# Cross-attention with a quantised feed-forward block: layer-norm tiles turned by DMA instead of by TensorE, earlier context load, new instruction orders

## The edit

Tiles of LN1 from batch 2 on and all tiles of LN2 are split into high and low parts as they stand (`xn_parts`), and one DMA transpose on SyncE's queue puts both parts of a tile into `xt`. The factor that ScalarE and VectorE applied is put into the variance. TensorE's 12 and 16 transposes for them, their places in PSUM and the waits that guarded these go away. Only the tiles of batches 0 and 1 are still turned by TensorE. The first piece of the context is loaded first from ScalarE's queue, ahead of the first two batches of x; the gains move to SyncE's queue; Wv, the third piece of Wk and Wq's last piece are issued earlier there. All engines' orders are new, those of the first steps and those in the loop; of the orders the beginning and TensorE's loop are shown.

```diff
-        xt_hi = sb("xt_hi", [P, KD, B * T], F16)
-        xt_lo = sb("xt_lo", [P, KD, B * T], F16)
+        xt = sb("xt", [P, 2, KD, B * T], F16)
+        xt_hi, xt_lo = xt[:, 0, :, :], xt[:, 1, :, :]
...
+        xn_parts = sb("xn_parts", [P, 2, 2, KD, P], F16)
...
-        def turn_view(s):
-
-            b = S_BANK[(s - 1) % 2] if s < NS else R_BANK
-            return b[:, 0:256].rearrange("p (k t) -> p k t", k=KD)
-
-        def ln_view(n):
-            if n == 0:
-                return U_BANK[:, :].rearrange("p (k t) -> p k t", k=KD), slice(0, 2 * T)
-            return turn_view(n + 1), slice(T * (n + 1), T * (n + 2))
-
-        def ln2_view(b):
-            return turn_view(NG * b + 10)
+        def ln_view():
+            return U_BANK[:, :].rearrange("p (k t) -> p k t", k=KD)
+
+        def ln_tile(b):
+            return xn1[:, DIM * b:DIM * b + DIM].rearrange("p (k f) -> p k f", k=KD)
+
+        def ln2_view():
+            return xn2[:, :].rearrange("p (f two) -> p two f", two=2)
...
             load_wk(1)
-            load_ct(0, 2)
+            load_wk(2)
             load_wq(0)
-            load_wk(2)
+            load_gain(0)
             load_wq(1)
             load_wk(3)
+            load_gain(1)
+            load_x()
             load_wq(2)
-            load_x()
             load_wo(0)
+            load_wv()
+            load_wq(3)
             turn_ctx(0, 0, 2)
-            load_wv()
             turn_ctx(1, 0, 2)
-            load_wq(3)
             load_ct(2, B)
...
+            def turn_ln(b):
+                sp.wait_ge(ln_lo, b)
+                sp.dma_start_transpose(
+                    xt[:, :, :, T * b:T * b + T].rearrange("p w k t -> p (w k) t"),
+                    xn_parts[:, b % 2, :, :, :].rearrange("p w k f -> p (w k f)")).then_inc(ln_landed[b % 2], 16)
+
+            def turn_ln2(b):
+                sp.wait_ge(ln2_lo, b + 1)
+                sp.dma_start_transpose(
+                    xt[:, :, :, T * b:T * b + T].rearrange("p w k t -> p (w k) t"),
+                    xn_parts[:, b % 2, :, :, :].rearrange("p w k f -> p (w k f)")).then_inc(ln2_landed[b % 2], 16)
...
             for t in range(DMA_KEYS, NS):
                 turn_keys(t)
+                if t - 4 < B:
+                    turn_ln(t - 4)
                 if t % 2 == 0 and (t - DMA_KEYS) // 2 + 1 < CH:
                     load_codes((t - DMA_KEYS) // 2 + 1)
                 if t % 3 == 0 and t // 3 - 2 < CH:
                     load_scales(t // 3 - 2)
+                if t % NG == 1 and t >= 13:
+                    turn_ln2((t - 13) // NG)
+            for b in range((NS - 14) // NG + 1, B):
+                turn_ln2(b)
...
+            act.dma_start(ct_f[:, 0:2 * T], ctx_t[:, 0:2 * T]).then_inc(w_in["ct_a"], 16)
             act.dma_start(x_sb[:, 0:2, :], x.rearrange("(b t) n -> t b n", t=T)[:, 0:2, :]).then_inc(x_in[0], 16)
-            act.dma_start(gains[:, 0:1], gq).then_inc(gains_in, 16)
-            act.dma_start(gains[:, 1:2], gk).then_inc(gains_in, 16)
...
             def ln_high(n):
-                act.wait_ge(ln_turned, n + 1)
-                src, t = ln_view(n)
-                nc.scalar.activation(xt_hi[:, :, t], src, ACT.Copy, scale=S_X).then_inc(ln_hi, 1)
+                if n == 0:
+                    act.wait_ge(ln_turned, 1)
+                    nc.scalar.activation(xt_hi[:, :, 0:2 * T], ln_view(), ACT.Copy, scale=S_X).then_inc(ln_hi, 1)
+                else:
+                    b = n + 1
+                    act.wait_ge(ln_norm, b + 1)
+                    need(act, ln_landed[b % 2], 16 * (b // 2 - 1))
+                    nc.scalar.activation(xn_parts[:, b % 2, 0, :, :], ln_tile(b), ACT.Copy).then_inc(ln_hi, 1)
...
             def ln2_high(b):
-                act.wait_ge(ln2_turned, b + 1)
-                nc.scalar.activation(xt_hi[:, :, T * b:T * b + T], ln2_view(b), ACT.Copy,
-                                     scale=S_X).then_inc(ln2_hi, 1)
+                act.wait_ge(ln2_norm, b + 1)
+                if b < 2:
+                    act.wait_ge(ln_landed[b % 2], 16 * (B // 2 - 1))
+                else:
+                    act.wait_ge(ln2_landed[b % 2], 16 * (b // 2))
+                nc.scalar.activation(xn_parts[:, b % 2, 0, :, :], ln2_view(), ACT.Copy).then_inc(ln2_hi, 1)
...
+            split("ct_a")
             split("wk0")
             split("wk1")
-            split("ct_a")
+            square_keys(0)
+            split("wk2")
             split("wq0")
...
             def ln_variances(n):
                 a, b = LN_PARTS[n]
                 dve.wait_ge(ln_mean, n + 1)
-                nc.vector.tensor_scalar(var_eps[:, a:b], mean_var[:, a:b, 1], EPS, None, ALU.add).then_inc(ln_var, 1)
+                nc.vector.tensor_scalar(var_eps[:, a:b], mean_var[:, a:b, 1], EPS, S_X ** -2 if n else 1.0,
+                                        ALU.add, ALU.mult).then_inc(ln_var, 1)
...
             def ln_low(n):
                 dve.wait_ge(ln_hi, n + 1)
-                src, t = ln_view(n)
-                nc.vector.scalar_tensor_tensor(out=xt_lo[:, :, t], in0=src, scalar=S_X, in1=xt_hi[:, :, t],
-                                               op0=ALU.mult, op1=ALU.subtract).then_inc(ln_lo, 1)
+                if n == 0:
+                    nc.vector.scalar_tensor_tensor(out=xt_lo[:, :, 0:2 * T], in0=ln_view(), scalar=S_X,
+                                                   in1=xt_hi[:, :, 0:2 * T], op0=ALU.mult,
+                                                   op1=ALU.subtract).then_inc(ln_lo, 1)
+                else:
+                    b = n + 1
+                    nc.vector.tensor_tensor(xn_parts[:, b % 2, 1, :, :], ln_tile(b), xn_parts[:, b % 2, 0, :, :],
+                                            ALU.subtract).then_inc(ln_lo, 1)
 
...
             def ln2_low(b):
                 dve.wait_ge(ln2_hi, b + 1)
-                cols = slice(T * b, T * b + T)
-                nc.vector.scalar_tensor_tensor(out=xt_lo[:, :, cols], in0=ln2_view(b), scalar=S_X,
-                                               in1=xt_hi[:, :, cols], op0=ALU.mult,
-                                               op1=ALU.subtract).then_inc(ln2_lo, 1)
+                nc.vector.tensor_tensor(xn_parts[:, b % 2, 1, :, :], ln2_view(), xn_parts[:, b % 2, 0, :, :],
+                                        ALU.subtract).then_inc(ln2_lo, 1)
...
+            split("ct_a")
+            split("wk0")
             ln_moments(0)
             ln_means(0)
-            gain()
-            split("wk0")
             ln_variances(0)
             split("wk1")
-            split("ct_a")
+            sum_keys(0)
             ln_norm_tile(0)
             ln_norm_tile(1)
+            split("wk2")
             split("wq0")
-            sum_keys(0)
             ln_low(0)
...
             def ln_turn(n):
-                dst, t = ln_view(n)
-                tiles = range(t.start // T, t.stop // T)
-                pe.wait_ge(ln_norm, tiles[-1] + 1)
-                if n:
-                    pe.wait_ge(exps, n + 1)
+                pe.wait_ge(ln_norm, 2)
                 for k in range(KD):
-                    for j, b in enumerate(tiles):
-                        ins = nc.tensor.transpose(dst[:, k, T * j:T * j + T],
+                    for b in range(2):
+                        ins = nc.tensor.transpose(ln_view()[:, k, T * b:T * b + T],
                                                   xn1[:, DIM * b + P * k:DIM * b + P * k + P], ident[:, :])
                 ins.then_inc(ln_turned, 1)
...
-            def ln2_turn(b):
-                pe.wait_ge(ln2_norm, b + 1)
-                need(pe, ln2_lo, b)
-                if b < B - 2:
-                    pe.wait_ge(exps, NG * b + 10)
-                else:
-                    pe.wait_ge(neg_topped, NS)
-                for k in range(KD):
-                    ins = nc.tensor.transpose(ln2_view(b)[:, k, :],
-                                              xn2[:, :].rearrange("p (f two) -> p two f", two=2)[:, k, :],
-                                              ident[:, :])
-                ins.then_inc(ln2_turned, 1)
-
...
-                if ln_slot(t - 1):
-                    pe.wait_ge(ln_lo, ln_slot(t - 1) + 1)
-                if batch_end(t - 8):
-                    pe.wait_ge(ln2_lo, (t - 8) // NG + 1)
...
                 if g == 0:
-                    pe.wait_ge(ln_lo, max(b, 1))
+                    if b < 2:
+                        pe.wait_ge(ln_lo, 1)
+                    else:
...
                 if u == 0:
-                    pe.wait_ge(ln2_lo, B // 2)
+                    for par in range(2):
+                        pe.wait_ge(ln2_landed[par], 16 * (B // 4))
...
             for s in range(LEAD, LAST):
+                if valid(s + 2):
+                    project_keys(s + 2)
+                if valid(s):
+                    score(s)
+                if valid(s):
+                    sum_queries(s)
+                if valid(s + 1):
```

(286 more changed lines are left out.)

168 lines of the change are left out of this document (64 added, 104 removed).

## The computation

```python
# x: (8, 128, 256), context: (8, 128, 128); 16 heads of 128; MLP 2048
x = x + attention(layernorm(x), context, Wq, Wk, Wv, Wo, gq, gk)
#   q, k: projected, then RMS-normalised in each head; softmax(q k^T / sqrt(128)) v, then Wo
x = x + ffn(layernorm(x), gate, up, down)   # 4-bit codes with a scale for every 32 values
#   ffn = (gelu_tanh(x @ gate^T) * (x @ up^T)) @ down^T
```

## Where the time went without the edit

| what | value |
|---|---|
| median of 3 runs | 332.51 us (331.99 to 333.02) |
| profiled execution, its own time | 333.49 us |
| its span in the trace | 331.7 us |
| busy in the span: PE, DVE, ACT, POOL | 313.2, 258.8, 226.4, 217.9 us |
| busy from 100 to 140 us: PE, DVE, ACT, POOL | 39.51, 37.08, 37.81, 36.22 us |
| busy from 15 to 20 us: PE, DVE, ACT, POOL | 2.90, 4.54, 4.64, 4.25 us |
| granted TensorE clock | 1.00 throughout |

### Its profile

The page is one execution under the profiler, slowest core; times in us unless marked ns, Lnnn a source line. Parts: engine busy times, 40 slices in busy tenths (PEclk is TensorE's granted clock), DMA queues, the critical chain, the costliest instruction groups (busy, mean ns, idle before and its releaser), DMA issues.

```text
span 331.7 us, 8216 instructions
## 1 busy us (share of the span) xinstructions
PE 313.2 (94%) x2968; PEld 227.2 (68%) x2968; DVE 258.8 (78%) x542; ACT 226.4 (68%) x557; POOL 217.9 (66%) x203
## 2 busy tenths in 40 slices
PE   0779999999999999999999999999999999999995
PEld 0468777878787878787878866565555566655554
DVE  2899999999999988999989887873578458733343
ACT  3879999999999999999999984243433244233221
POOL 1398999878879899888897994685055708540000
PEclk9999999999999999999999999999999999999999
DMA  7992057472745271515151400000000000000011
GB/s 200 361 310 98 2 53 184 102 144 50 154 87 122 74 159 34 114 34 114 35 112 34 65 2 0 3 1 0 2 0 2 0 0 2 0 2 1 0 65 63
DMA packets 39543, 23.07 MB, mean 70 GB/s; under 512 B 31440, under 2 KB 35664, under 8 KB 39376
## 3 DMA queue, kind: packets, MB, share of 16 engines
q1 hardware_dynamic: 38944, 22.29, 28.3%
q10 hardware_dynamic: 560, 0.26, 0.3%
HBM read 14.16 MB, written 1.05 MB: 46 GB/s over the span
## 4 chain that ended last, share of the span: by engine, by line
PE 47%; DVE 21%; POOL 14%; issue 9%; DMA 4%; SPq 2%; ACT 1%; DVEq 0%; ACTq 0%; POOLq 0%
PE bank L1216 14%; PE bank L1218 14%; PE bank L1217 14%; POOL roots L458 8%; DVE q_ring L893 4%; DVE bank L871 4%; DVE pt_ring L886 3%; DVE squares L901 3%; PE bank L1240 2%; DMA stage<-wv_t 2%; POOL ffn L487 2%; POOL xn L470 2%; SPq L339 2%; DMA gains<-gk 2%; POOL pn L436 1%
## 5 line engine op out<-in xcount | busy, mean ns | idle before, releaser
L604 ACT ACTIVATE prob<-bank,neg_top,roots 128x128 f32<-128x128 f32 x128 | 57.2, 471 | 0.0
L487 POOL TENSOR_TENSOR ffn<-stage,sc_hi 128x512 f16<-128x512 f16 (+1 forms) x30 | 32.5, 1103 | 36.9 <-DVE stage L964 36.9
L656 ACT ACTIVATE prob<-bank 128x512 f32<-128x512 f32 x32 | 19.1, 597 | 52.8 <-PE bank L1218 52.8
L458 POOL TENSOR_TENSOR roots<-squares,mhalf 128x8 f32<-128x8 f32 x23 | 43.3, 1881 | 15.7 <-DVE squares L916 14.5
L986 DVE SCALAR_TENSOR_TENSOR bank<-bank,prob 128x512 f32<-128x512 f32 x32 | 22.3, 697 | 35.3 <-ACT prob L656 35.2
L1216 PE MATMUL bank<-xt_hi,ffn 128*128 128x512 f16 x128 | 48.5, 379 | 0.0
L1217 PE MATMUL bank<-xt_lo,ffn 128*128 128x512 f16 x128 | 48.5, 379 | 0.0
L1218 PE MATMUL bank<-xt_hi,ffn 128*128 128x512 f16 x128 | 48.5, 379 | 0.0
L1216 PE MATMUL bank<-xt_hi,wq_hi 128*128 128x128 f16 x256 | 44.5, 219 | 0.7 <-DVE q_ring L893 0.4
L1217 PE MATMUL bank<-xt_lo,wq_hi 128*128 128x128 f16 x256 | 44.5, 219 | 0.0
L1218 PE MATMUL bank<-xt_hi,wq_lo 128*128 128x128 f16 x256 | 44.5, 219 | 0.0
(11 more groups left out here) (113 smaller groups left out, 967.3 us busy)
## 6 DMA issues: line engine op xcount, KB each, us to landing
stage<-packed SPq DMA_DIRECT2D x8, 384.0 KB, 3.7
stage<-scales SPq DMA_DIRECT2D x64, 48.0 KB, 2.3
stage<-wq SPq DMA_DIRECT2D x4, 512.0 KB, 8.3
stage<-wo SPq DMA_DIRECT2D x2, 1024.0 KB, 11.8
stage<-wk SPq DMA_DIRECT2D x4, 256.0 KB, 6.0
stage<-wv_t SPq DMA_DIRECT2D x1, 1024.0 KB, 7.5
out<-x_sb SPq DMA_DIRECT2D x8, 128.0 KB, 1.8
x_sb<-x SPq DMA_DIRECT2D x1, 768.0 KB, 11.5
```

Source lines behind the costliest of these rows:

```text
L458: nc.gpsimd.tensor_tensor(roots[:, n % 4, :, :].rearrange("p w h -> p (w h)"), squares[:, n % 4, :, :].rearrange("p w h -> p (w h)"), mhal ...
L487: ins = nc.gpsimd.tensor_tensor(dst[:, :, k], mags[:, :, k], sc[:, k].unsqueeze(1).broadcast_to([P, 2, b - a]), ALU.mult)
L604: ins = nc.scalar.activation(prob[:, t % 2, h], S_BANK[t % 2][:, h], ACT.Exp, scale=query_part(roots, t)[:, i:i + 1], bias=neg_top[:, t % ...
L656: nc.scalar.activation(prob[:, u % 2, :], bank[GATE[u % 2]][:, :], ACT.Gelu_apprx_tanh, scale=1.0 / (S_F * S_X)).then_inc(gelued, 1)
```

## On the chip

Run time went up by 2.3%.

| | before | changed |
|---|---|---|
| median | 332.65 us (4 runs, 331.99 to 333.02) | 340.49 us (4 runs, 339.60 to 341.02) |
| ratio | 1 | 1.0228, 95% interval 1.0214 to 1.0242 |
| span of the profiled execution | 331.7 us | 339.1 us |

A forecast was written before the change was run, and what follows sets the result against it. The prediction took the filled kernel to be bound by TensorE first, busy 39.51 of 40 us, ScalarE and VectorE close behind. Its terms, -3.1 - 1.5 + 0.5 = -4.1 us, took 332.5 to 328.4 us, range 325.2 to 332.2.

The forecast's parts named there:

- 28 transposes less, 3.1 us of TensorE's work: On TensorE: 12 of 16 LN1 and all 16 LN2 transposes go, at about 0.11 us each, saving 3.1 us.
- The earlier start, 2 to 3 us, of which 1.5 would be kept: At the start: context first in ScalarE's queue, projection 2 to 3 us before 8.87 us; 1.5 us estimated kept.
- A DMA transpose takes 1.23 us of queue and lands in 3.1 us: New DMA transposes: each costs 1.23 us of queue time and should land in about 3.1 us.
- No wait comes of the DMA transposes, as the LN tiles are ready two steps ahead: DMA-turned LN tiles: ready about two steps ahead of use, so no wait counted except perhaps for the last LN2 tile.
- Perhaps 1 us for the last LN2 tile, half of it in the sum: Last LN2 tile: a wait of perhaps 1 us; the sum carries +0.5 us.
- The way to the other side: VectorE and ScalarE hold TensorE by 0.2 us in each of 32 steps, 334.8 us: Redrawn order: VectorE and ScalarE, 93% and 95% busy, cost TensorE 6.4 us, giving 334.8 us; slower had chance 0.16.

## Review

### Why the prediction was wrong

The forecast was 328.4 us, 1.2% faster; measured was 340.49 us, 2.3% slower than 332.65.

**The main cause.** The kernel loses by two new waits of TensorE, each worth about 3.5 us, which outweigh the 3.1 us of work that it no longer does:

- In the redrawn first steps a VectorE operation of 128x2 elements came beside a 2.12 us GpSimd operation and took 1.96 us instead of 0.15. TensorE waited 1.95 us for what stood behind it, and its granted clock then fell from 1.00 to 0.50 (2.4 to 1.2 GHz) for some three us. With this one operation moved the kernel took 336.96 us.
- The LN transposes went into the queue of the key transposes. Key tiles behind an LN tile and eight scale loads (3.7 to 4.7 us of queue) were issued up to 3.9 us late, and TensorE waited 4.5 us before four scorings; 1.2 us of this was for a tile issued only 0.5 us late that landed 4.9 us after its issue. With the scale loads in one issue of the same bytes the kernel took 337.05 us; the same edit leaves the kernel before as it was (332.86 us).

With both edits it took 334.71 us.

**Step by step.**

- *28 transposes less, 3.1 us of TensorE's work.* Right as work: the trace has 28 instructions fewer; 0.11 us for each stays an estimate. As a gain it never showed: the fastest kernel without them, with both edits, took 334.71 us.
- *The earlier start, 2 to 3 us, of which 1.5 would be kept.* The first key projection did start 2.1 us earlier, at 6.79 us, and 1.2 us of it was left at the scoring of step 0 (19.38 us instead of 20.55, with the same 80 instructions of TensorE ahead of it). Then the wait for the negation took it all: the query projection of step 2 began at 25.9 us (24.6 before). With the small VectorE operation moved, the scoring of step 6 began at 54.10 us, before it had been 55.55; so the size of the gain was near, and what failed is that the sum put the redrawn first steps at nothing. It had no line for which operations of VectorE and GpSimd now run side by side. This is the first step that failed.
- *A DMA transpose takes 1.23 us of queue and lands in 3.1 us.* Right as a rule: 1.19 to 1.3 us (2.1 at most), landing in a median of 2.5 us.
- *No wait comes of the DMA transposes, as the LN tiles are ready two steps ahead.* The second step that failed. It holds for the LN1 tiles themselves; the waits, 4.5 us, came to their neighbours in the queue. The sum lacked a line for what stands behind the new transposes, and what lead the redrawn loop leaves it: keys were normalised 7.5 us before their scoring instead of 9.8, and landed 0.7 us ahead instead of 2.1.
- *Perhaps 1 us for the last LN2 tile, half of it in the sum.* Near: a wait of 1.7 us, where the kernel before waited 0.3; from the first feed-forward matmul to the end it comes to 0.7 us.
- *The way to the other side: VectorE and ScalarE hold TensorE by 0.2 us in each of 32 steps, 334.8 us.* The kernel did become slower, but not by this mechanism. TensorE's waits for VectorE's normalised keys, mixed values and queries came to 3.1 us, against 2.3 before, and the largest losses were single waits of 1 to 2 us, not a drift of every step. With the old loop behind the new first steps (335.87 us) the waits for normalised keys alone are 4.5 us in the trace.

**Was it the new orders or the DMA turning?** Neither alone. With the DMA turning in the old orders and with the old loads the kernel took 341.66 us: there ScalarE waited 5.31 us for an LN1 buffer to be turned, TensorE idled 4.3 us, and its clock fell after that. That loss comes from where the LN1 transposes stood in SyncE's queue and from two buffers; whether another place would let the old orders stand was not tried. The orders that were drawn cost 3.5 us in the first steps and lead in the loop.

**Two engines side by side.** The VectorE operation on 128x2 elements started 0.19 us after GpSimd's and ended 0.03 us after it; at its new place, started 0.48 us before GpSimd's end, it took 0.51 us. So it waited for the other's end. Not every VectorE operation does: beside the same GpSimd operation, with the small one moved, the negation took its usual 0.16 us and a reduction of 128x516 elements 0.68 us. The Trainium skill's page "SBUF — State Buffer", section "Who interferes with whom", states that a VectorE instruction in a two-port mode and a GpSimd instruction share a port pair, and that whichever starts first holds it for its whole length while the other is blocked rather than slowed; the trace agrees, with these numbers, but no row shows the mode of the operation.

The loop has more of this. VectorE makes the keys' low part 26 times, with both inputs in SBUF; before and after:

```profile
L865 DVE TENSOR_TENSOR kn<-ffn,kn 128x512 f16<-128x512 f32 x26 | 18.4, 707 | 0.0
L902 DVE TENSOR_TENSOR kn<-ffn,kn 128x512 f16<-128x512 f32 x26 | 23.1, 890 | 0.4
```

In the changed kernel ten of the 26 took 0.99 to 1.33 us, each beside a GpSimd multiplication; in the kernel before most stood beside a power of 128x8 elements and took 0.66 to 0.69 us. So the redrawn loop also makes key tiles ready later; what that costs was not measured by itself.

**What stays open.** Of the 2 us by which 334.71 us is above the kernel before, 0.7 us lies behind the first feed-forward matmul, where the last LN2 tile is waited for: 138.04 us from there to the end, against 137.37. For the rest there are candidates: the low part of the mixed values (1.8 us in six waits in the changed kernel, 1.1 in three before), and key tiles that land late though issued in time. In the slowest execution with both edits one landed 8.2 us after its issue; TensorE waited 1.96 us for it, and its clock fell. None of these was taken away by itself. Whether a redrawn order can keep the 3.1 us was not tried.

### What to carry to other kernels

Before moving work to a DMA queue, list what stands behind it in that queue and how long before use each is ready: the cost comes to the neighbour with the least lead, not to the moved transfer. When orders are redrawn, look for VectorE operations on SBUF that now stand beside a long GpSimd operation, and in particular for small ones that a waiting engine needs. Work taken off the busiest engine is not yet a gain: count the lead of every operand that the new order shortens, for here 3.1 us less work came with 10.5 us of new waits and lower clock. Where loads are joined to shorten a queue, look also at how long what is issued behind them takes to land.

### What the runs showed of the hardware

A 128x2 VectorE operation took 1.96 us beside a GpSimd operation of 2.12 us, and 0.15 to 0.28 us at its other places in the kernels before and after. After 1.95 us of idle TensorE the granted clock fell to 0.50, while TensorE was already at work again; with that wait at 0.22 us it stayed at 1.00. It fell likewise after an idle time of 4.3 us (the turning in the old orders) and of 1.96 us (both edits), and stayed at 1.00 after the waits of 1.80 and 1.73 us in the changed kernel. The fall does not come in every execution: of the four of the changed kernel, three have a mean clock of 0.994 or 0.995 and took 340.17 to 341.02 us, and one has 0.999 and took 339.60. Loads of the same 384 KB took 3.82 us of the issuing queue in eight pieces and 0.65 us in one; a key tile issued right behind such a joined load landed after 7.2 and 8.2 us in two traces, where the median is 3.2 to 3.3.
